# Grouped attention: three float32r terms instead of six bf16 terms, two heads side by side in the array

## What was changed

Keys and queries are split into two float32r parts, high and low, and three products of parts are stacked: 48 rows, plus two rows for the maximum. The stack is held twice for the keys, in partitions 0 to 49 and 64 to 113; even heads of the queries stand in the first half and odd heads in the second. Each score product and each maximum product is now issued as a pair, one in each half of the rows, and a pair of maxima takes two banks of the ring of three at once (`take_two`). The key split moves from GpSimd to VectorE, the projection adds into the activations directly, the separate residual add and the buffers `u1` and `inv` are gone, and the squares of the layer norm are made one tile at a time in two buffers.

```diff
-TERMS = [(0, 0), (0, 1), (1, 0), (1, 1), (0, 2), (2, 0)]
+TERMS = [(0, 0), (0, 1), (1, 0)]
 TERM_ROWS = HD2 * len(TERMS)
+ROWS = 64
...
-    kf, qf = sb("kf", [P, S]), sb("qf", [P, T])
-    k_part, q_part = sb("k_part", [P, 3, S], BF16), sb("q_part", [P, 3, T], BF16)
-    k_st = sb("k_st", [TERM_ROWS + 3, KV2, S], BF16)
-    q_st = sb("q_st", [TERM_ROWS + 3, 2, 2 * G2, T], BF16)
+    raw_q = ExitStack()
+    qf = raw_q.enter_context(nc.sbuf_tensor("gq_qf", [P, T], F32))
+    raw_q.close()
+    q_lo = sb("q_lo", [P, T], F32R)
+    q_hi = sb("q_hi", [P, T], F32R)
+    k_part = sb("k_part", [P, 2, T], F32R)
+    k_st = sb("k_st", [ROWS + TERM_ROWS + 2, KV2, S], F32R)
+    q_st = sb("q_st", [ROWS + TERM_ROWS + 2, 2, 2, G2 // 2, T], F32R)
     v_st = sb("v_st", [P, KT, KV2, 32])
     probs = [sb(f"probs{i}", [P, 2, T]) for i in range(4)]
     raw = [sb(f"raw{i}", [P, T]) for i in range(2)]
     att = [sb(f"att{i}", [P, T]) for i in range(4)]
-    inv = sb("inv", [P, T])
-    u1 = sb("u1", [P, FT, T])
     std = sb("std", [P, T])
+    sq = [sb("sq", [P, T]), std]
     mx, mxc = sb("mx", [P, G2, QT, 2]), sb("mxc", [P, G2 * QT])
-    m_f = sb("m_f", [G2 * QT, P])
-    m_part = sb("m_part", [G2 * QT, 3, P], BF16)
+    m_part = sb("m_part", [G2 * QT, 2, P], F32R)
...
+        def flat(name, n):
+
+            return scratch[name].rearrange("p i s -> p (i s)")[:, 0:2 * n].bitcast(F32)
+
+        k_parts = [flat("k", S), flat("k2", S)]
+        q_parts = [flat("q", T), flat("q2", T)]
+
         def stack_rows(b, heads, done):
 
             for t, (_, i) in enumerate(TERMS):
-                src = scratch["k"].rearrange("(h p) i s -> i p h s", p=HD2)[i]
-                sp.dma_start(k_st[t * HD2:(t + 1) * HD2, heads, :], src[:, heads, :]).then_inc(done, 16)
+                src = k_parts[i].rearrange("(h p) s -> p h s", p=HD2)
+                for at in (0, ROWS):
+                    sp.dma_start(k_st[at + t * HD2:at + (t + 1) * HD2, heads, :].bitcast(F32), src[:, heads, :]).then_inc(done, 16)
 
         def stack_keys(b):
-            sp.wait_ge(k_split, b + 1)
-            wait(sp, k_last, b * 16 * len(TERMS))
-            sp.dma_start(scratch["k"], k_part[:]).then_inc(k_out, 16)
-            sp.wait_ge(k_out, b * 16 + 16)
+            wait(sp, k_last, b * 16 * STACKS)
+            for half in range(2):
+                sp.wait_ge(k_split, 2 * b + half + 1)
+                for i in range(2):
+                    sp.dma_start(k_parts[i][:, half * T:(half + 1) * T], k_part[:, i].bitcast(F32)).then_inc(k_out, 16)
+            sp.wait_ge(k_out, (b + 1) * 64)
             stack_rows(b, slice(0, EARLY), k_stacked)
 
         def stack_last_keys(b):
@@ -1761,18 +1775,24 @@
         def stack_queries(b, g):
             n = b * FT + g // 2
             sp.wait_ge(q_split, n + 1)
-            wait(sp, q_stacked, n * 16 * len(TERMS))
-            sp.dma_start(scratch["q"], q_part[:]).then_inc(q_out, 16)
-            sp.wait_ge(q_out, n * 16 + 16)
+            wait(sp, q_stacked, n * 16 * STACKS)
+            for i, part in enumerate((q_hi, q_lo)):
+                sp.dma_start(q_parts[i], part[:].bitcast(F32)).then_inc(q_out, 16)
+            sp.wait_ge(q_out, n * 32 + 32)
             for t, (i, _) in enumerate(TERMS):
-                src = scratch["q"].rearrange("(h p) i s -> i p h s", p=HD2)[i]
-                sp.dma_start(q_st[t * HD2:(t + 1) * HD2, g // 2 % 2, :, :], src).then_inc(q_stacked, 16)
+                src = q_parts[i].rearrange("(u j p) s -> j p u s", p=HD2, j=2)
+                for j in range(2):
+                    at = j * ROWS + t * HD2
+                    sp.dma_start(q_st[at:at + HD2, g // 2 % 2].rearrange("p g u t -> p (g u) t").bitcast(F32), src[j])\
+                        .then_inc(q_stacked, 16)
 
         def stack_max(b, g):
             sp.wait_ge(m_split, b * KV2 + g + 1)
-            for i in range(3):
-                sp.dma_start(q_st[TERM_ROWS + i:TERM_ROWS + i + 1, g // 2 % 2, g % 2 * G2:(g % 2 + 1) * G2, :],
-                             m_part[:, i, :]).then_inc(m_stacked, 16)
+            for i in range(2):
+                for j in range(2):
+                    at = j * ROWS + TERM_ROWS + i
+                    sp.dma_start(q_st[at:at + 1, g // 2 % 2, g % 2].bitcast(F32), m_part[j * 8:(j + 1) * 8, i, :].bitcast(F32))\
+                        .then_inc(m_stacked, 16)
...
-        def split(part, whole, step, done, before):
-
-            pool.sem_inc(passed, 1)
-            nc.gpsimd.tensor_copy(part[:, 0], whole[:]).then_inc(step, 1)
-            pool.wait_ge(step, before + 1)
-            nc.gpsimd.tensor_tensor(whole[:], whole[:], part[:, 0], ALU.subtract).then_inc(step, 1)
-            pool.wait_ge(step, before + 2)
-            pool.sem_inc(passed, 1)
-            nc.gpsimd.tensor_copy(part[:, 1], whole[:]).then_inc(step, 1)
-            pool.wait_ge(step, before + 3)
-            nc.gpsimd.tensor_tensor(part[:, 2], whole[:], part[:, 1], ALU.subtract).then_inc(done, 1)
-
-        def keys(b):
-            pool.wait_ge(k_made, b + 1)
-            wait(pool, k_out, b * 16)
-            split(k_part, kf, k_step, k_split, b * 3)
-
         def queries(b, g):
             n = b * FT + g // 2
             pool.wait_ge(q_made, n + 1)
-            wait(pool, q_out, n * 16)
-            split(q_part, qf, q_step, q_split, n * 3)
+            wait(pool, q_out, n * 32)
+            pool.sem_inc(passed, 1)
+            nc.gpsimd.tensor_copy(q_hi[:], qf[:]).then_inc(q_step, 1)
+            pool.wait_ge(q_step, n + 1)
+            nc.gpsimd.tensor_tensor(q_lo[:], qf[:], q_hi[:].bitcast(F32), ALU.subtract).then_inc(q_split, 1)
...
+        def take_two(base):
+
+            n = use[0]
+            use[0] += 2
+            pe.wait_ge(dve_free, base + max(n + 2, RING))
+            return dve_bank[n % RING], dve_bank[(n + 1) % RING]
...
-        def maximum(b, g, i, base):
-
-            qt, h, half = i // (2 * G2), i // 2 % G2, i % 2
+        def maxima(b, g, i, base):
+
+            qt, unit, half = i // (2 * G2), i // G2 % 2, i // 2 % 2
             if i == 0:
-                pe.wait_ge(q_stacked, (b * FT + g // 2 + 1) * 16 * len(TERMS))
+                pe.wait_ge(q_stacked, (b * FT + g // 2 + 1) * 16 * STACKS)
                 if g == 0:
-                    pe.wait_ge(k_stacked, (b + 1) * 16 * len(TERMS))
+                    pe.wait_ge(k_stacked, (b + 1) * 16 * STACKS)
                 if g == EARLY:
-                    pe.wait_ge(k_last, (b + 1) * 16 * len(TERMS))
-            nc.tensor.matmul(take(base)[:], q_st[0:TERM_ROWS, g // 2 % 2, g % 2 * G2 + h, qt * P:(qt + 1) * P],
-                             k_st[0:TERM_ROWS, g, half * T:(half + 1) * T], start=True, stop=True).then_inc(dve_full, 1)
+                    pe.wait_ge(k_last, (b + 1) * 16 * STACKS)
+            for j, bank in enumerate(take_two(base)):
+                rows = slice(j * ROWS, j * ROWS + TERM_ROWS)
+                nc.tensor.matmul(bank[:], q_st[rows, g // 2 % 2, g % 2, unit, qt * P:(qt + 1) * P],
+                                 k_st[rows, g, half * T:(half + 1) * T], start=True, stop=True).then_inc(dve_full, 1)
...
             pe.wait_ge(score_free, n * UNITS + 2 * kt + unit + 1)
             for j in range(2):
-                h = g % 2 * G2 + 2 * unit + j
-                mm = nc.tensor.matmul(score[unit][:, j, :], k_st[:, g, kt * P:(kt + 1) * P], q_st[:, g // 2 % 2, h, :],
-                                      start=True, stop=not masked)
-                if masked:
+                rows = slice(j * ROWS, j * ROWS + TERM_ROWS + 2)
+                mm = nc.tensor.matmul(score[unit][:, j, :], k_st[rows, g, kt * P:(kt + 1) * P],
+                                      q_st[rows, g // 2 % 2, g % 2, unit, :], start=True, stop=not masked)
+            if masked:
+                for j in range(2):
                     mm = nc.tensor.matmul(score[unit][:, j, :], ident[:], maskT[:, kt, :], start=False, stop=True)
             mm.then_inc(score_full, 1)
...
         def layer_var(b, base):
-            pe.wait_ge(squared, b + 1)
             bank = take(base)
             for kt in range(FT):
-                mm = nc.tensor.matmul(bank[:], mean_of[:], u1[:, kt, :], start=kt == 0, stop=kt == FT - 1)
-            mm.then_inc(dve_full, 1)
+                pe.wait_ge(squared, b * FT + kt + 1)
+                mm = nc.tensor.matmul(bank[:], mean_of[:], sq[kt % 2][:], start=kt == 0, stop=kt == FT - 1)
+                mm.then_inc(sq_free, 1)
+            pe.wait_ge(sq_free, (b + 1) * FT + 2)
+            pe.sem_inc(dve_full, 1)
...
                     scores(b, g, kt, unit, masked)
-                    for i in maxima_of(kt)[unit:unit + 1] if nx else ():
-                        maximum(*nx, i, base)
+                    if nx and unit == 0:
+                        maxima(*nx, maxima_of(kt)[0], base)
                 if kt == 1 and g == 0:
                     values(b, base)
                 if kt > 0:
```

(86 more changed lines are left out.)

## The computation

```python
def _gqa_forward(hidden_state, encoder_hidden_state, encoder_attention_mask, Wq, bq, Wk, bk, Wv, bv, Wo, bo, gamma, beta):
    b, l, _ = hidden_state.shape
    s = encoder_hidden_state.shape[1]
    q = hidden_state @ Wq + bq
    k = encoder_hidden_state @ Wk + bk
    v = encoder_hidden_state @ Wv + bv
    q = q.reshape(b, l, KVH, GROUPS, HD).transpose(0, 2, 3, 1, 4)
    k = k.reshape(b, s, KVH, HD).transpose(0, 2, 1, 3)
    v = v.reshape(b, s, KVH, HD).transpose(0, 2, 1, 3)
    scale = 1.0 / jnp.sqrt(jnp.asarray(HD, q.dtype))
    scores = jnp.einsum('bkgld,bksd->bkgls', q, k) * scale
    scores = scores + encoder_attention_mask[:, :, None, :, :]
    attn = jax.nn.softmax(scores, axis=-1)
    out = jnp.einsum('bkgls,bksd->bkgld', attn, v)
    out = out.transpose(0, 3, 1, 2, 4).reshape(b, l, H)
    out = out @ Wo + bo
    x = out + hidden_state
    mu = jnp.mean(x, axis=-1, keepdims=True)
    var = jnp.var(x, axis=-1, keepdims=True)
    return (x - mu) * jax.lax.rsqrt(var + EPS) * gamma + beta
```

## The kernel as it stood

| what | before |
|---|---|
| median of 3 runs | 5050.94 us (5043.23 to 5055.0) |
| the profiled execution, its span | 5044.21 us, 5042.3 us |
| PE busy over the span | 4155.0 us (82%) |
| DVE busy over the span | 3278.6 us (65%) |
| ACT busy over the span | 1442.8 us (29%) |
| POOL busy over the span | 1600.9 us (32%) |

### Its profile

One profiled execution on the slowest core, in us unless ns is written; L12 is line 12 of the kernel. 1 busy time (PEld: TensorE's weight loads), 2 busy tenths in 40 slices (PEclk: granted clock), 3 DMA queues, 4 the chain that ended last, 5 costly groups with the idle time before them and its releaser, 6 DMA issues. The chain is left out here.

```text
span 5042.3 us, 49345 instructions
## 1 busy us (share of the span) xinstructions
PE 4155.0 (82%) x14432; PEld 1575.2 (31%) x14498; DVE 3278.6 (65%) x4134; ACT 1442.8 (29%) x2072; POOL 1600.9 (32%) x1057
## 2 busy tenths in 40 slices
PE   6898999699987777776886998998986877777679
PEld 2333334244432222222332232332322222222234
DVE  5767666311117888888335877877885688888933
ACT  1323333211102222222212544444443212222212
POOL 1656656400005545454010010101000554545501
PEclk8999999899989899898997999999998989999889
DMA  3111111200010000000022131212201000000000
GB/s 122 49 41 56 33 54 43 85 17 17 17 68 22 15 23 15 15 15 15 26 80 40 37 72 37 60 23 63 46 10 68 22 15 15 15 22 15 15 35 25
DMA packets 75658, 184.13 MB, mean 37 GB/s; under 512 B 13328, under 2 KB 46864, under 8 KB 70416
## 3 DMA queue, kind: packets, MB, share of 16 engines
q1 hardware_dynamic: 71376, 156.00, 10.6%
q0 software_dynamic: 4032, 25.17, 1.4%
HBM read 140.76 MB, written 39.85 MB: 36 GB/s over the span
## 5 line engine op out<-in xcount | busy, mean ns | idle before, releaser
L2123 DVE TENSOR_REDUCE gq_mx<-gq_dve_bank 128x1 f32<-128x512 f32 x1024 | 639.9, 684 | 156.5 <-PE gq_dve_bank L1923 149.6
L2278 ACT ACTIVATE gq_probs<-gq_score 128x1024 f32<-128x1024 f32 x512 | 497.1, 1021 | 549.4 <-PE gq_score L1941 540.0
L1439 POOL TENSOR_TENSOR at_total<-at_total,at_probs 128x1024 f32<-128x1024 f32 x192 | 449.7, 2378 | 68.8 <-ACT at_probs L1399 68.8
L663 POOL TENSOR_TENSOR L1tm_states<-L1tm_states,L1tm_r 128x512 f32<-128x512 f32 x256 | 332.6, 1302 | 324.9 <-DVE L1tm_states L397 323.9
L663 POOL TENSOR_TENSOR L3tm_states<-L3tm_states,L3tm_r 128x512 f32<-128x512 f32 x256 | 332.6, 1302 | 323.9 <-DVE L3tm_states L397 322.9
L1399 ACT ACTIVATE at_probs<-at_score 128x1024 f32<-128x1024 f32 x256 | 250.9, 1022 | 589.7 <-PE at_score L1111 539.6
L1923 PE MATMUL gq_dve_bank<-gq_k_st,gq_q_st 96*128 96x512 bf16 x1024 | 366.1, 397 | 52.7 <-DMA gq_q_st<-q_parts 25.9
L1280 DVE TENSOR_REDUCE at_mx<-at_dve_bank 128x1 f32<-128x512 f32 x512 | 316.6, 683 | 46.8 <-PE at_dve_bank L1094 44.8
L1941 PE MATMUL gq_score<-gq_q_st,gq_k_st 99*128 99x512 bf16 x1024 | 313.5, 388 | 34.0 <-DMA gq_q_st<-gq_m_part 18.8
L397 DVE TENSOR_TENSOR_SCAN L1tm_states<-L1tm_w,L1tm_states,L1tm_kv_bank 128x512 f32<-128x512 f32 x256 | 325.0, 1270 | 4.0 <-ACT L1tm_w L568 3.9
L397 DVE TENSOR_TENSOR_SCAN L3tm_states<-L3tm_w,L3tm_states,L3tm_kv_bank 128x512 f32<-128x512 f32 x256 | 324.9, 1270 | 4.0 <-ACT L3tm_w L568 3.9
(11 more groups left out here) (355 smaller groups left out, 6886.0 us busy)
## 6 DMA issues: line engine op xcount, KB each, us to landing
at_k_st<-k_parts SPq DMA_DIRECT2D x48, 256.0 KB, 4.4
gq_q_st<-q_parts SPq DMA_DIRECT2D x96, 128.0 KB, 5.0
at_ctxT<-context SPq DMA_DIRECT2D x4, 2048.0 KB, 7.3
k_parts<-at_k_part SPq DMA_DIRECT2D x16, 512.0 KB, 2.6
ml_mask_b<-L_mask SPq DMA_DIRECT2D x4, 2048.0 KB, 7.2
L1tm_v_st<-v_parts SPq DMA_DIRECT2D x16, 512.0 KB, 3.5
gq_ctxT<-context POOLq DMA_DIRECT2D x4, 2048.0 KB, 11.6
gq_mask<-L_mask POOLq DMA_DIRECT2D x16, 512.0 KB, 8.8
```

What stands on the lines that cost most here:

```text
L663: nc.gpsimd.tensor_tensor(at, at, r[:, ft % 2], ALU.mult).then_inc(rs_done, 1)
L1439: nc.gpsimd.tensor_tensor(heads, probs[unit][:] if kt == 1 else heads, probs[i % 4][:], ALU.add)\
L2123: nc.vector.tensor_reduce(mx[:, h, qt, half:half + 1], full(base)[:], AX_X, ALU.max).then_inc(dve_free, 1)
L2278: nc.scalar.activation(probs[i % 4][:], score[unit][:], ACT.Exp).then_inc(score_free, 1)
```

## Forecast, written ahead of the run

VectorE was taken to set the key tile's pace, through the three-bank loop, and to be the chain between groups. Loop, group ends and residual add gave 5051 - 20 - 22 - 5 = 5004 us, range 4945 to 5080.

## Measured

New time over old: 1.0168, so slower.

The changed kernel takes 5129.5 us (median of 4 runs, 5124.56 to 5147.18), the kernel before 5047.08 us beside it: ratio 1.0168, 95% interval 1.014 to 1.0197. The forecast was 5004 us, faster than before; the changed kernel is 82 us slower than the kernel before.

A forecast was written before the change was run, and what follows sets the result against it.

The forecast's parts named there:

- A float32r product streams at bf16's pace, a pair costs 0.25: Key tile, TensorE: with float32r at bf16's pace and overlapping row halves, a pair costs about 0.25 us instead of 0.44.
- The loop through three banks: Key tile: a pair waits for the first reduce of the pair ahead; loop 2.77, taken as 2.75 us, worth 20 us.
- 256 tiles: Main loop of the grouped stage: 256 key tiles, so 0.1 us of one is 26 us.
- Between groups VectorE is the chain, 22 us: Between groups: five small steps become two, first copy to reciprocal falls from 1.34 to about 0.6 us, some 22 us saved.
- The residual add, an estimated 5 us: The residual add of its own goes away, saving an estimated 5 us.
- The clock: Risk to the slower side: granted clock falls with a less busy TensorE; no size given; slower in all 0.25.
- The rival that the prediction put at 5106 us: Key tile: halves do not overlap or float32r streams at half pace; pair 0.44, loop 3.15 us; slower in all 0.25.

## Review

### Why the prediction was wrong

**The main cause is the float32r type of the stacked parts.** With the same change made in bf16 (three terms, two row halves, pairs, same order, but fewer bits in the scores, so no equal replacement) the kernel takes 4994.4 us; in float32r 5129.5; before 5047. So the type, with the bytes that come with it, costs 135 us, and the rest of the change gains 53. By the traces, 70 us of this lie in the key tiles inside the groups (one key tile is one pass over 128 keys), 34 at the ends of the groups and 20 at the start of the stage; TensorE's granted clock acts inside the first two. These were undone together, so each one's share is read from the traces and was not tried by itself.

**"A float32r product streams at bf16's pace, a pair costs 0.25": this step failed.** A pair is two products, one in each half of the array's rows. The halves do overlap: a pair takes less than the 0.44 us of two full bf16 products. But it took 0.33 us in float32r and 0.23 in bf16, and VectorE's reduce began 0.54 us after it and not 0.43. Weight loads took 200 ns each against 93 in bf16 of the same shape. That the load is what a pair waits for is plausible and was not tried by itself.

**The loop through three banks was foreseen and is right.** The forecast held that a pair waits for the first reduce of the pair ahead. It summed 2.77 us for the loop and went on with 2.75. Measured is 2.95, of which 0.11 is the later reduce and about 0.17 the two dearer pairs, while weigh (the products of probabilities and values) was 0.08 shorter than taken. In bf16 the same loop was 2.71. Two kernels bear the loop out. The old six-term kernel with its maxima merely issued as such pairs went from 2.84 to 3.14 us a tile and lost 57 us. The changed kernel with its maxima waiting for one bank at a time, and two of four issued apart, fell from 2.95 to 2.70 and gained 66 us. The order and the type are not two sums to be added: the type lengthens the products, and the order is what makes their length count. The forecast also counted 256 tiles; only 192 of the 255 steps from block to block keep the loop's pace, so 0.1 us of a tile is worth 19 us and not 26.

The Trainium skill, page "TensorEngine Tiling (Array Packing)", section "Performance Considerations", says that packing speeds up TensorE but not the emptying of PSUM. The trace agrees: four reduces took VectorE 2.49 us a tile before and 2.57 after. With 2.49 of the 2.84 us taken by them, less than 0.4 us of a tile was ever to be had.

**"Between groups VectorE is the chain, 22 us": failed.** The split of the turned maxima did shrink from five steps to two, but the reciprocal behind it then waited for the normalisation product, 24.2 us over the 28 reciprocals from 2725 to 3830 us, where before it waited for nothing. Even at full clock the way from the first copy to the reciprocal was 1.06 us, against 1.34 before and the forecast 0.6; at half clock it was 2.0. Removing the work uncovered a wait of nearly its own length. All ends of groups together took 528 us after and 516 before; with the change in bf16 they took 494.

**The residual add, an estimated 5 us, is not what failed.** It had taken VectorE 2.29 us per sequence, and the stage's last instruction came 4.9 us sooner after the last weigh block; the squares made tile by tile have a part in this that was not tried by itself.

**The bytes were passed over.** The prediction left the doubled key bytes out of its sum. At the start of the stage the first maximum product followed the issue of the last query part by 28.2 us, by 17.0 before, and by 13.7 with the change in bf16. The shorter split, which sent the query parts sooner, took back 7 of these 11 us: from the stage's first product to the first maximum product it took 45.9 us after and 41.9 before. The first 32 maximum products, with nothing beside them, then took 23.6 us as pairs in place of 18.1, and 18.3 where the float32r products waited for one bank at a time: these 5.5 us are the loop's and not the bytes'. The rest of the 13.6 us by which the first weigh block came later, 4.0 us, lies ahead of the stage's first product, where executions of the same code differ by as much as 7 us, so it need not belong to the change.

**The clock was named as a risk, and given no price.** The granted clock of the stage fell from 0.98 to 0.90, and 38 tiles ran at 3.15 to 5.1 us where there had been 15. Together they lie 56 us above the median tile, and the 15 did 16: 40 us, as much as any other item. Of the 38, 31 ran at a mean granted clock below 0.75. With products that nothing reads put into TensorE's waits the clock returned to 0.96 and the kernel took 5112.3 us, so at least 17 us of the kernel's time hang on it. Why the clock fell stays open: with the change in bf16, TensorE is as empty and the clock is 0.95.

The rival that the prediction put at 5106 us, a pair at 0.44 and a loop of 3.15, named the right place and overshot it: the halves overlap, the pair is 0.33 and the loop 2.95. That the kernel came out slower still is due to the clock, the ends of the groups and the start of the stage.

### What to carry to other kernels

Before products are paired or regrouped, write down the loop that the banks close (product, reduce, freed bank, whatever stands in the queue up to the next product) and put measured lengths of the new kind of product in it: here 0.1 us more in the pair and 0.1 us more up to the reduce turned a 2.71 us loop into 2.95, on either side of the 2.84 that was there. A wait that falls due behind removed work can take its whole place; look for what the next instruction needs besides it. A kernel part that doubles the bytes in a queue delays whatever stands behind them, most of all at the start of a stage. When a stage's start has moved, see first where its first instruction stands: here 4 of 13.6 us stood ahead of it.

### What the hardware showed that was not expected

- Two float32r products of 48 rows and 512 columns, one in each row half, take 0.33 us as a pair, against 0.23 in bf16. Weight loads take 200 ns against 93.
- The granted clock did not go by TensorE's busy time. In the 840 us from 2760 to 3600, the float32r kernel with single maxima was busy for 741 us and had 0.91; the six-term bf16 kernel with pairs was busy for 744 and had 0.98. The changed kernel was busy for 678 us and had 0.90; the same change in bf16 was busy for 667 and had 0.95. In both comparisons the float32r kernel has the lower clock. Why was not tried: the first two kernels differ in terms, halves and order besides the type, and the second two in the bytes.
